# Attention order placed by estimated time, values of two key tiles together, one denominator block per pair, chained steps split by engine

**Profiler page.** How to read it: one execution, slowest core, us unless ns; L and a number is a source line. 1 busy time by engine, 2 the same in 40 slices (tenths; PEclk the granted TensorE clock), 3 DMA queues, 4 the chain that set the end, 5 groups by cost and what they waited for, 6 DMA issues and landing times.

```text
span 1302.8 us, 17123 instructions
## 1 busy us (share of the span) xinstructions
PE 1134.0 (87%) x5584; PEld 620.3 (48%) x5585; DVE 798.3 (61%) x1403; ACT 470.9 (36%) x1019; POOL 634.8 (49%) x318
## 2 busy tenths in 40 slices
PE   6998879979787989899899989989998987988892
PEld 4543334434344445344444444444433344888882
DVE  8666975777756766674775767666633513544444
ACT  2200000000353444434444444554566631444441
POOL 8388863776111515217327524644483572334341
PEclk8999888989786979778789889999998998999996
DMA  5576747647310202002001100400000002312116
GB/s 209 202 267 257 252 170 271 233 149 276 112 53 1 66 5 56 15 1 66 5 1 42 29 1 1 146 1 1 1 18 1 1 18 55 113 54 57 53 52 206
DMA packets 45366, 114.50 MB, mean 88 GB/s; under 512 B 8885, under 2 KB 26333, under 8 KB 36573
## 3 DMA queue, kind: packets, MB, share of 16 engines
q1 hardware_dynamic: 39789, 102.41, 23.7%
q0 software_dynamic: 4352, 9.05, 2.0%
q10 hardware_dynamic: 1152, 2.10, 0.4%
HBM read 90.79 MB, written 14.32 MB: 81 GB/s over the span
## 4 chain that ended last, share of the span: by engine, by line
PE 47%; DVE 14%; issue 3%; ACT 2%; POOL 2%; DMA 1%; SPq 0%; ACTq 0%; POOLq 0%; DVEq 0%
PE ps L1345 12%; DVE mx L1107 10%; PE ps L1481 8%; PE ps L1388 6%; PE ps L1544 6%; PE ps L1364 5%; PE ps L1563 3%; PE ps L1555 2%; ACT pb L752 1%; POOL pb L654 1%; DMA kst<-result_rows 1%; POOL dispatched_rows L661 1%; DVE rd L1090 1%; PE ps L1526 1%; PE ps L1441 1%
## 5 line engine op out<-in xcount | busy, mean ns | idle before, releaser
L1107 DVE TENSOR_REDUCE mx<-ps 128x1 f32<-128x512 f32 (+3 forms) x576 | 336.7, 636 | 199.2 <-PE ps L1388 156.9
L752 ACT ACTIVATE pb<-ps 128x512 f32<-128x512 f32 (+2 forms) x576 | 299.0, 566 | 334.0 <-PE ps L1481 239.8
L654 POOL TENSOR_TENSOR pb<-pb 128x2048 f32<-128x2048 f32 (+2 forms) x58 | 240.8, 4151 | 315.2 <-PE ps L1345 314.9
L1388 PE MATMUL ps<-kst,qst 96*128 96x512 f32 (+3 forms) x576 | 269.6, 492 | 40.4 <-DVE mx L1107 27.2
L1481 PE MATMUL ps<-qst,kst 97*128 97x512 f32 (+2 forms) x576 | 252.3, 456 | 8.9 <-ACT pb L752 8.4
L1273 PE MATMUL ps<-ring,gs 128*128 128x512 f32 x512 | 244.7, 617 | 6.8 <-DMA ring<-adj_t 4.0
L637 POOL TENSOR_TENSOR acc_p<-acc_p,ring 128x1024 f32<-128x1024 f32 x80 | 200.1, 2501 | 22.2 <-DMA ring<-adj_t 13.9
L1388 PEld LDWEIGHTS ps<-kst,qst 96*128 96x128 f32 x576 | 117.4, 205 | 137.4 <-DVE mx L1107 102.9
L1481 PEld LDWEIGHTS ps<-qst,kst 97*128 97x128 f32 x576 | 116.4, 204 | 102.1 <-issue 60.2
L1345 PE MATMUL ps<-pb,v 128*32 128x512 f32 (+3 forms) x1152 | 163.4, 695 | 0.0
L1273 PEld LDWEIGHTS ps<-ring,gs 128*128 128x128 f32 x512 | 97.2, 198 | 106.4 <-issue 99.9
(11 more groups left out here) (191 smaller groups left out, 1236.2 us busy)
## 6 DMA issues: line engine op xcount, KB each, us to landing
ring<-adj_t SPq DMA_DIRECT2D x64, 1024.0 KB, 4.8
qst<-hl SPq DMA_DIRECT2D x96, 64.0 KB, 2.0
pb<-dispatched_rows SPq DMA_DIRECT2D x72, 66.0 KB, 1.9
kst<-result_rows SPq DMA_DIRECT2D x8, 512.0 KB, 7.5
kst<-hl SPq DMA_DIRECT2D x48, 64.0 KB, 2.0
w<-w_t SPq DMA_DIRECT2D x1, 2728.0 KB, 10.2
cs<-cos_t SPq DMA_DIRECT2D x8, 256.0 KB, 3.1
cs<-sin_t SPq DMA_DIRECT2D x8, 256.0 KB, 3.2
```

The source lines that it names most:

```text
L654: nc.gpsimd.tensor_tensor(pb[:, even % PB, :, lo:CH], pb[:, even % PB, :, lo:CH], pb[:, odd % PB, :, lo:CH], ALU.add).then_inc(s_add, 1)
L752: nc.scalar.activation(pb[:, sn % PB, h, lo:CH], ps[:, n % SB, lo:CH], ACT.Exp, scale=SCALE).then_inc(s_exp, 1)
L1107: nc.vector.reduce_max(mx[:, TPC * h + t, k:k + 1], bank[:, 0:w], X_AXIS).then_inc(free(o), 1)
L1388: last = nc.tensor.matmul(bank[:, 0:w], qst[0:STACK, c % QS, h, P * t:P * t + P], kst[0:STACK, h // 2, CH * k:CH * k + w], start=True, sto ...
```

**Old kernel.**

| | before |
|---|---|
| time, median of 3 (lowest to highest) | 1307.6 us (1305.69 to 1308.49) |
| the profiled execution: time, span | 1304.92 us, 1302.8 us |
| mean granted TensorE clock | 0.895 |
| TensorE matmul busy | 1134.0 us (87%) |
| VectorE busy | 798.3 us (61%) |
| GpSimd busy | 634.8 us (49%) |
| ScalarE busy | 470.9 us (36%) |
| TensorE busy from 500 to 1000 us, per 100 us | 91.92, 91.40, 92.78, 92.14, 90.97 |

**Reference program.**

```python
# x: (4096, 128), adj: (4096, 4096)
f = layernorm(x)
x = x + concat([f, (adj @ (f @ neigh_W.T)) / (adj.sum(1) + 1)]) @ lin_W.T
u = layernorm(x)
h = rmsnorm(u, ln1_w)
q, k, v = rope(h @ wq.T), rope(h @ wk.T), h @ wv.T       # 4, 2 and 2 heads of 32
att = softmax(where(causal, q k^T / sqrt(32), -1e30))
u = u + (att @ v) @ wo.T
flat = rmsnorm(u, ln2_w)
probs = softmax(flat @ router_w.T)                        # top 2 of 8, renormalised
x = x + u + sum_e weight_e * ((silu(flat @ w1[e].T) * (flat @ w3[e].T)) @ w2[e].T)
```

**Modification.** The order is now filled by a running estimate of TensorE's time (`now`) and no longer by a count of scores. The values of a pair's two steps come after the first step of the next pair, one step earlier than before, followed by the addition. All pairs but two go through GpSimd's addition. The steps that finish a chunk stand at given key tiles (`AFTER_AT`, stretched by 1.5, by 1.0 in chunk 1 and 1.3 in chunk 2). The normalisation "fn" is split from its transposes "ft", the last routing steps "rf" from "cu", and the last reduction of the maxima "mr" from its transpose "mt". The denominators are first copied out of PSUM by ScalarE ("evden"), and the reciprocals are taken in SBUF; TensorE may start on the next chunk's denominators when the copy is done.

```diff
@@ -26,10 +26,15 @@
-SPREAD = [54, 54, 54, 56, 57, 58, 58, 56]
+SPREAD = [0.85, 0.9, 0.9, 0.92, 0.93, 0.94, 0.94, 0.9]
 PROJ_AT, PROJ_GAP = 2, 2
-AFTER_SHARE = 0.6
+
+AFTER_AT = {"r0": 2.3, "r1": 2.6, "r2": 2.9, "r3": 3.2, "yd": 3.4, "wo": 3.8, "sum": 4.2, "fn": 4.8, "ft": 5.6,
+            "rt": 6.0, "rx": 6.3, "rf": 7.2, "cu": 7.7}
+MAXIMA_LAG = 2.0
+AFTER_STRETCH = {1: 1.0, 2: 1.3}
+SCORE_COST, MASK_COST, VALUES_COST, DEN_COST = 0.24, 0.12, 1.0, 0.45
 RING = 4
 GRP = TPC
@@ -39,8 +44,8 @@
 FOLDS = 2
 QS = 3
 PB = 6
-DIRECT = {0: (0, 1), 1: (0, 2), 2: (1, 3), 3: (1, 4), 4: (4,), 5: (5,), 6: (6,), 7: (4, 9, 15)}
-DISPATCHES = 2
+DIRECT = {0: (0,), 7: (15,)}
+DISPATCHES = {2: 2}
 SB = 3
 IB = 3
 SCALE = 1.0 / float(np.sqrt(np.float32(HD)))
@@ -286,6 +291,7 @@
         s_add = sem("probabilities_paired")
         s_den = sem("denominators_added")
         s_y = sem("values_evacuated")
+        s_dv = sem("denominators_evacuated")
         s_rd = sem("denominators_inverted")
         s_yd = sem("attention_divided")
         s_sqa = sem("attention_squares")
@@ -336,7 +342,7 @@
         NORM = ("n1", "n2", "n3", "n4", "hrow")
         DIVIDE = ("r0", "r1", "r2", "r3", "yd")
-        AFTER = DIVIDE + ("wo", "sum", "ft", "rt", "rx", "cu")
+        AFTER = DIVIDE + ("wo", "sum", "fn", "ft", "rt", "rx", "rf", "cu")
         PROJECT = ("qa", "qb", "v", "kk")
         def items_of(c):
@@ -347,8 +353,8 @@
             if c == -1:
                 one = scores(1)
-                return ([(k, n) for n in range(2) for k in PROJECT] + scores(0) + [("mt", 0)]
-                        + one[:3] + [(k, 2) for k in PROJECT] + one[3:] + [("mt", 1)])
+                return ([(k, n) for n in range(2) for k in PROJECT] + scores(0) + [("mr", 0), ("mt", 0)]
+                        + one[:3] + [(k, 2) for k in PROJECT] + one[3:] + [("mr", 1), ("mt", 1)])
             if c == 0:
                 return [("nat", NCH - 1)] + [(k, NCH - 1) for k in NORM]
@@ -359,16 +365,11 @@
             if c + 2 < NCH:
                 for n, k in enumerate(PROJECT):
                     among.insert(PROJ_AT + (PROJ_GAP + 1) * n, (k, c + 2))
-            return among + [("mt", c + 1)]
-
-        def after_at(c, slots):
-
-            begin = 2 * 2 * NH
-            end = max(slots * SPREAD[c] / 64, begin + 2 * NH + 6)
-            rest = len(AFTER) - len(DIVIDE) - 1
-            return ([begin + 1 + 2 * n for n in range(4)] + [begin + 2 * NH]
-                    + [int(begin + 2 * NH + 1 + (end - begin - 2 * NH - 1) * AFTER_SHARE * n / rest) for n in range(rest)]
-                    + [int(end)])
+            return among + [("mr", c + 1), ("mt", c + 1)]
+
+        def after_at(c):
+
+            return [2 + (AFTER_AT[k] - 2) * AFTER_STRETCH.get(c, 1.5) for k in AFTER]
         EARLY = {2: 4, 3: 12, 4: 12, 5: 12, 6: 12}
         n_early = sum(EARLY.values())
@@ -382,61 +383,72 @@
         N_STEPS = steps_before(NCH)
         N_PAIRS = N_STEPS // 2
-        direct = {steps_before(c) // 2 + m for c in range(NCH) for m in DIRECT[c]}
+        direct = {steps_before(c) // 2 + m for c in range(NCH) for m in DIRECT.get(c, ())}
         def adds_before(m):
             return sum(k not in direct for k in range(m))
+        def cost(c, key):
+
+            lo = max(0, P * (key - TPC * c))
+            return SCORE_COST * (CH - lo) / CH + MASK_COST * (key >= TPC * c)
+
         waiting = []
-
-        def behind_pair(m):
-
-            out = []
-            if m - 1 >= 0:
-                out += [("values", 2 * m - 2), ("values", 2 * m - 1)]
-                if m - 1 not in direct:
-                    out.append(("add", m - 1))
-            if m - 2 >= 0:
-                out.append(("den", m - 2))
-            for _ in range(DISPATCHES):
-                if waiting:
-                    out.append(waiting.pop(0))
-            return out
-
         for c in range(NCH):
             its = items_of(c)
-            n_pairs = 2 * (c + 1)
-            slots = 2 * NH * n_pairs
-            sent = filled = 0
-            turns = list(zip(after_at(c, slots), [(k, c - 1) for k in AFTER])) if c else []
-            for mm in range(n_pairs):
-                m = steps_before(c) // 2 + mm
-                for sn in (2 * m, 2 * m + 1):
-                    for h in range(NH):
-                        ORDER.append(("score", sn, h))
-                        filled += 1
-                        upto = min(len(its), len(its) * filled * 64 // (slots * SPREAD[c]))
-                        ORDER += its[sent:upto]
-                        sent = upto
-                        while turns and turns[0][0] <= filled:
-                            it = turns.pop(0)[1]
-                            ORDER.append(it)
-                            if it[0] == "cu":
-                                waiting += [("dispatch", it[1], n) for n in range(2 * TPC)]
-                ORDER += behind_pair(m)
-                if mm == 0 and c:
-                    ORDER.append(("evacuate", c - 1))
+            n_keys = TPC * (c + 1)
+            total = sum(NH * cost(c, key) + VALUES_COST + DEN_COST / 2 for key in range(n_keys))
+            due = [SPREAD[c] * total * n / len(its) for n in range(len(its))]
+            if its[-1][0] == "mt":
+                due[-1] = due[-2] + MAXIMA_LAG
+            turns = list(zip(after_at(c), AFTER)) if c else []
+            now = 0.0
+
+            def emit_due(done_keys):
+                while due and due[0] <= now:
+                    due.pop(0)
+                    ORDER.append(its.pop(0))
+                while turns and turns[0][0] <= done_keys:
+                    ORDER.append((turns.pop(0)[1], c - 1))
+                    if ORDER[-1][0] == "cu":
+                        waiting.extend(("dispatch", c - 1, n) for n in range(2 * TPC))
+
+            for key in range(n_keys):
+                sn = steps_before(c) + key
+                for h in range(NH):
+                    ORDER.append(("score", sn, h))
+                    now += cost(c, key)
+                    emit_due(key + 0.2 * (h + 1))
+                if sn % 2 == 0 and sn:
+                    ORDER += [("values", sn - 2), ("values", sn - 1)]
+                    if key == 0:
+                        ORDER.append(("evacuate", c - 1))
+                    now += 2 * VALUES_COST
+                    if (sn - 2) // 2 not in direct:
+                        ORDER.append(("add", (sn - 2) // 2))
+                if sn % 2 == 0 and sn >= 4:
+                    m = (sn - 4) // 2
+                    ORDER.append(("den", m))
+                    if key == 2:
+                        ORDER.append(("evden", c - 1))
+                    now += DEN_COST
+                emit_due(key + 1)
+                for _ in range(DISPATCHES.get(c, 1)):
+                    if waiting:
+                        ORDER.append(waiting.pop(0))
+            ORDER += its
+            assert not turns
         ORDER += waiting
         ORDER += [("values", N_STEPS - 2), ("values", N_STEPS - 1), ("evacuate", NCH - 1)]
-        for m in (N_PAIRS - 2, N_PAIRS - 1):
-            if m == N_PAIRS - 1 and m not in direct:
-                ORDER.append(("add", m))
-            ORDER.append(("den", m))
+        ORDER += [("den", N_PAIRS - 2), ("den", N_PAIRS - 1), ("evden", NCH - 1)]
         ORDER += [(k, NCH - 1) for k in AFTER]
         ORDER += [("dispatch", NCH - 1, n) for n in range(2 * TPC)]
-        NO_BANK = ("score", "values", "add", "den", "evacuate", "dispatch", "sum", "rx", "weights") + NORM[:4] + DIVIDE
-        ITEM = {}
+        NO_BANK = ("score", "values", "add", "den", "evacuate", "evden", "dispatch", "sum", "fn", "rx", "rf", "mr",
+                   "weights") + NORM[:4] + DIVIDE
+        ITEM, ITEMS_BEFORE = {}, {}
         for o in first_items[:n_early] + ORDER:
+            if o[0] == "mr":
+                ITEMS_BEFORE[o[1]] = len(ITEM)
             if o[0] not in NO_BANK:
                 ITEM[o] = len(ITEM)
@@ -760,6 +772,12 @@
                     if c == NCH - 1:
                         nc.scalar.activation(warm[:, 0:1], eps6[:, :], ACT.Sqrt).then_inc(s_warm, 1)
+                elif o[0] == "evden":
+                    c = o[1]
+                    act.wait_ge(s_den, steps_before(c + 1) // 2)
+                    if c:
+                        act.wait_ge(s_yd, c)
+                    nc.scalar.copy(rd[:, :], ps[:, SB + 1, :]).then_inc(s_dv, 1)
                 elif o[0] == "v":
                     values_out(o)
                 elif o[0] in NORM[:4]:
@@ -771,10 +789,11 @@
                     c = o[1]
                     await_read(act, ("wo", c))
                     nc.scalar.activation(sqa[:, :, :], us[:, TPC * c:TPC * c + TPC, :], ACT.Square).then_inc(s_sqa, 1)
-                elif o[0] == "ft":
+                elif o[0] == "fn":
                     act.wait_ge(s_ss, o[1] + 1)
                     nc.scalar.activation(sta[:, 1, :], sta[:, 0, :], ACT.Sqrt, bias=eps6[:, 0:1],
```

(25 more changed lines are left out.)

**Predicted.** TensorE was taken to bound the attention stage. Removed work 11, waits 27, less 4 returning, clock 2, less 1 for the copy gave 35 us at best; three quarters, 27 us, gave 1281 us, range 1262 to 1299.

**Outcome.** New time over old: 1.0362, so slower.

| | before | changed |
|---|---|---|
| time, median of 4 (lowest to highest) | 1308.05 us (1305.69 to 1321.87) | 1357.61 us (1356.21 to 1361.79) |
| ratio to before, 95% interval | | 1.0362 [1.0286, 1.0437], slower |
| attention stage, first score to the last copy of values | 718.4 us | 776.7 us |
| TensorE busy in it, idle in it | 648.8, 69.6 us | 671.3, 105.4 us |
| granted TensorE clock in it | 0.88 | 0.86 |

The account below looks back on a forecast made before the run.

Parts of the forecast that it names:

- 35 us at best: Whole change: 11 + 27 - 4 + 2 - 1 us summed as the gain, of which three quarters, 27 us, were forecast.
- TensorE sets the time: Attention stage, about 430 to 1040 us: TensorE, busy for 90% or so with an in-order queue, was taken as limit.
- the evener spacing: Row-maxima products in attention: more even placing was to save a third of the 14.9 us of waits behind single maxima.
- The waits that were to vanish: TensorE's waits in attention: some 27 us less together, of which 3 to 5 us would come back in waits for additions.
- 18.3 us for the normalised rows: TensorE's six waits of about 3 us: splitting "fn" from "ft" should take nearly all of them.
- 6.7 us for the reduced maxima: TensorE's wait for the reduced maxima: should go with "mr" placed earlier.
- The 11 us of removed denominators: Denominator products: 12 fewer sets at 1.0 us each give about 11 us, with GpSimd's extra 50 us of additions mostly hidden.
- the strongest way to the slower side: GpSimd's additions come late, TensorE waits 3 to 4 us in each of a dozen pairs, near 1318 us; slower 0.10.
- The split of the denominators: ScalarE's copy ahead of the reciprocals: exposed only after the last chunk, about 0.7 us more.
- The clock: TensorE's granted clock in attention: fewer gaps may win back a few us, counted as 2 us.

**Why the prediction was wrong.**

The forecast was 1281 us; 1357.6 us were measured, against 1308.1 us before. (The sum had 35 us at best and took three quarters of it as 27; they are 26.)

**The main cause is where the row-maxima products stand.** The new order emits the maxima that fall due during a set of values and denominators in one burst behind it (43 of its 49 bursts hold 5 to 8), and finishes the last of them, with their transpose, only 4 scores ahead of the next chunk. With the maxima spread evenly among the scores, and three reciprocals moved a few places back, the changed kernel took 1324.0 us; with the maxima and their transpose earlier alone 1333.5 us; with both 1306.7 us, a ratio of 0.9969 [0.9948, 0.999] to the kernel before. The bursts alone, put into the kernel before, made it 1364.8 us. So the placing of the maxima carries the whole loss of 50 us. What remains to explain is why no gain stands behind it; the parts below give that.

**The step that failed: "TensorE sets the time", and "the evener spacing" of the maxima.** I took a busy share of 90% for a TensorE that is the limit, and costed the change by TensorE work removed and TensorE waits removed. But a record of a score or a maximum lasts 0.4 to 0.5 us while the next can start after 0.23 us; before, maxima behind maxima started 0.341 us apart and scores behind scores 0.489 us, by the medians. For these products the limits inside a pair of key tiles are VectorE (a maximum every 0.60 us) and ScalarE (an exponential every 0.48 us), and they overlap only when scores and maxima come in turn. In the changed kernel maxima behind maxima started 0.590 us apart. I called the new spacing evener and counted a third of the 14.9 us of waits behind single maxima as a gain; they became 40.3 us. The spacing is even in the estimated time, but that is a sum that jumps, and so it is uneven in the queue. Counting the items between two sets of values in the order would have shown it: 6 in a row where there had been one or two (chunk 5).

**The waits that were to vanish did vanish.** The 18.3 us for the normalised rows became 2.7 us and the 6.7 us for the reduced maxima 1.9 us. That part of the sum, nearly all of 25 us, came true with 20.4 us. But the wait for the reduced maxima was only the front of a chain: transpose, copy and four transfers, 4.3 us in all, must end before the next chunk's first score. Moved to the end of the chunk it became 19.8 us of waits for the transfers at six chunk starts. The sum had no term for the chain's end; with the maxima earlier five of the six waits were gone.

**The 11 us of removed denominators are no gain.** The products took 9.8 us less. But in the kernel before, with only these 12 sets left to GpSimd's additions, the time was 1314.8 us for 1309.2, a ratio of 1.0041 [1.0022, 1.0059], with 9.7 us more of idle time and 30.6 us more at the lower clock. TensorE did not wait for the additions, which was the strongest way to the slower side that I named (to 1318 us): waits for them were 0.2 us in the changed kernel, and what made it slower was another thing. What I left out was that an addition of GpSimd (4.1 us) can hold VectorE: a normalisation of 0.69 us took 4.96 us when it started inside one, and TensorE waited 3.54 us behind it. In the changed kernel such cases gave 16.1 us of TensorE's waits, all within the bursts. The Trainium skill, "SBUF — State Buffer", section "SBUF: two separate sides", says that VectorE, in an operation with two SBUF inputs, and GpSimd lock a shared port pair for a whole instruction. The trace agrees for the normalisation: it ended 0.6 us behind the addition in which it had begun.

**The split of the denominators showed in every chunk.** I had the copy exposed only after the last chunk, for 0.7 us. VectorE stood for it 26.0 us in seven chunks (12.2 us once before the reciprocals in the kernel before), and TensorE waited 9.6 us in the stage for the divided values, where before it did not. With even and early maxima the latter is 3.6 us, so this term is small beside the others.

**The clock went the other way.** I expected 2 us back. The attention stage was at the lower clock level for 222.1 us, against 173.7 us, some 10 us of work by the count of matmuls that started there (781 for 635). Around each of the four longest waits for maxima (3.09 to 5.74 us) the level fell, so that the work behind them went on at half speed. It does not follow the idle time alone: the earlier maxima took away 24.8 us of idle time and only 3.4 us at the lower level. What sets the level here stays open.

**The earlier values are no gain.** With even and early maxima, values behind the second step of a pair again and the finishing steps a key tile later, the kernel took 1298.9 us, a ratio of 0.991 [0.9878, 0.9943] to the kernel before, against 1306.7 us and 0.9969 with them behind the first. I had given this part no term. That is the best that the parts of the change came to: some 10 us of the 27 forecast.

**What to carry to other kernels.**

When an order is laid out by estimated time, list what it emits: items that fall due while the estimate jumps come out as a burst, and a burst on one consumer starves the other. Alternate products that go to different consumers, so that VectorE and ScalarE drain side by side. Where TensorE writes into a few banks in turn and waits for each to be read, judge it by the distance of its starts and not by its busy share. Place the tail of a chain by its whole length, transfers included, and before work is moved to GpSimd, look at what VectorE does on SBUF in the time of it.

**What was not expected of the hardware.**

- Records of scores and maxima of 512 columns last 0.4 to 0.5 us at the higher clock, and the next matmul starts 0.23 us behind, at the tenth percentile, in the kernels before and changed. In the kernel before with bursts, the same instructions counted 30 us more of busy time, some 10 us of it by the clock (an estimate), beside 28 us more of idle time.
- Not every instruction of VectorE is held up by an addition of GpSimd. In the changed kernel the normalisation (0.69 to 4.96 us), comparisons (0.42 to 4.68 us) and a conversion of 128x8 numbers (0.17 to 4.30 us) were. Ten reciprocals of 128x128 in SBUF (at most 0.95 us) that began inside additions were not, and reductions out of PSUM went on during them, one every 0.6 us.
- What a wait is given as is not what its removal brings: early maxima gave 24.1 us, of which the vanished transfer waits are 14.8, and even maxima gave 33.7 us though the wait named for them fell by 3.3 us.
